# The last batch's value products: fp32 replaced by three fp32r passes

### What does this kernel compute?

```python
B, T, C = (8, 512, 256); HID = 4 * C
...
kk = jnp.einsum('btc,hc->bth', xk, Wck)
kk = jnp.square(jax.nn.relu(kk))
kv = jnp.einsum('bth,ch->btc', kk, Wcv)
rkv = jax.nn.sigmoid(jnp.einsum('btc,oc->bto', xr, Wcr)) * kv
return x + rkv
...
x = x + 0.5 * _L0_ffn_ref(_layernorm(x, axis=-1), L0_ffn_W, L0_ffn_b, L0_ffn_ids, L0_ffn_weights)
```

### What does the change do?

For the last batch alone, `kk` and the weight are each split into an fp32r high part and an fp32r remainder, and each fp32 product becomes three fp32r ones. ACT writes the square of each key block twice, rounded into `kk_hi` and in place into `kk`; DVE subtracts. ACT copies the weight into `wcv_hi` at the end of the iteration of batch 6, and DVE subtracts in the iteration of batch 7. The high parts lie over tiles that have been read by then (`y1s_2` to `y1s_5`, two of `x1`); the low parts lie in place of `kk` and `wcv_sb`. ACT's order for the last batch changes too: a block's two squares stand between the relus, and the channel gate comes after all squares. On DVE the first four key remainders come before the two halves of `add_second(6)`, the other four behind them.

```diff
+        kk_hi, kk_lo = in_place_of(f"y1s_{EARLY[0]}", "kk_hi", [P, HB, T]), in_place_of("kk", "kk_lo", [P, HB, T])
+        wcv_hi = [in_place_of(f"x1_{b % X1}", f"wcv_hi_{i}", [P, HB // 2, C]) for i, b in enumerate((LAST - 2, LAST - 1))]
+        wcv_lo = in_place_of("wcv_sb", "wcv_lo", [P, HB, C])
...
+                dst = by_tiles(last_bank(LAST_KV, j), j)[:, t - LAST_PARTS[j][0], :]
+                tok = slice(t * P, (t + 1) * P)
+                if t == 0 and 0 in part:
+                    pe.wait_ge(s_wcv_lo, 1)
                 for n in part:
+                    high = wcv_hi[n // (HB // 2)][:, n % (HB // 2), :]
                     if t == 0:
-                        pe.wait_ge(sq_done, HB * LAST + n + 1)
-                    last = nc.tensor.matmul(by_tiles(last_bank(LAST_KV, j), j)[:, t - LAST_PARTS[j][0], :], kk[:, n, t * P:(t + 1) * P], wcv_sb[:, n, :],
-                                            start=n == 0, stop=n == HB - 1)
+                        pe.wait_ge(kk_hi_done, n + 1)
+                    nc.tensor.matmul(dst, kk_hi[:, n, tok], high, start=n == 0, stop=False)
+                    nc.tensor.matmul(dst, kk_hi[:, n, tok], wcv_lo[:, n, :], start=False, stop=False)
+                    if t == 0:
+                        pe.wait_ge(kk_lo_done, n + 1)
+                    last = nc.tensor.matmul(dst, kk_lo[:, n, tok], high, start=False, stop=n == HB - 1)
...
+            def last_key_parts(n):
+
+                act.wait_ge(relu_done, HB * LAST + n + 1)
+                nc.scalar.activation(kk_hi[:, n, :], kk[:, n, :], ACT.Square).then_inc(kk_hi_done, 1)
+                key_square(LAST, n)
+
+            def last_weight_high():
+                act.wait_ge(s_wcv, 1)
+                act.wait_ge(xs_done, BANKS * LAST)
+                for i in range(2):
+                    last = nc.scalar.activation(wcv_hi[i][:, :, :], wcv_sb[:, i * HB // 2:(i + 1) * HB // 2, :], ACT.Copy)
+                last.then_inc(s_wcv_hi, 1)
...
+                if e == LAST:
+                    break
                 key_square(e, 0)
...
+                if e == LAST - 1:
+                    last_weight_high()
                 if has(f):
                     h2_of(f)
                     past_ck(f)
                     key_input_high(f)
                     past_cr(f)
+            key_relu(LAST, 4)
+            for n in range(HB - 5):
+                last_key_parts(n)
+                key_relu(LAST, n + 5)
+            for n in range(HB - 5, HB):
+                last_key_parts(n)
+            channel_gate(LAST)
             for j in range(len(LAST_PARTS)):
                 last_high(j)
...
+            def last_weight_rest():
+                dve.wait_ge(s_wcv_hi, 1)
+                for i in range(2):
+                    some = slice(i * HB // 2, (i + 1) * HB // 2)
+                    last = nc.vector.tensor_tensor(wcv_lo[:, some, :], wcv_sb[:, some, :], wcv_hi[i][:, :, :].bitcast(F32), ALU.subtract)
+                last.then_inc(s_wcv_lo, 1)
+
+            def last_key_rest(n):
+                dve.wait_ge(kk_hi_done, n + 1)
+                dve.wait_ge(sq_done, HB * LAST + n + 1)
+                nc.vector.tensor_tensor(kk_lo[:, n, :], kk[:, n, :], kk_hi[:, n, :].bitcast(F32), ALU.subtract).then_inc(kk_lo_done, 1)
...
-                elif has(e - 1):
+                else:
                     second_rest(e - 1)
+                    last_weight_rest()
+                    for n in range(HB // 2):
+                        last_key_rest(n)
                 if has(e - 1):
                     add_second(e - 1, 0)
                     add_second(e - 1, 1)
...
                 if e == LAST:
+                    for n in range(HB // 2, HB):
+                        last_key_rest(n)
                     break
```

More of the change, by code:

```diff
@@ L136, in build @@
         kk = sb("kk", [P, HB, T])
+        kk_hi, kk_lo = in_place_of(f"y1s_{EARLY[0]}", "kk_hi", [P, HB, T]), in_place_of("kk", "kk_lo", [P, HB, T])
+        wcv_hi = [in_place_of(f"x1_{b % X1}", f"wcv_hi_{i}", [P, HB // 2, C]) for i, b in enumerate((LAST - 2, LAST - 1))]
+        wcv_lo = in_place_of("wcv_sb", "wcv_lo", [P, HB, C])
+        assert HB // 2 * C == NT * C and HB * T == (B - 4) * NT * C
         wck_raw = kk[:, 0:CH * HID // T, :].rearrange("p n t -> p (n t)").rearrange("p (h o) -> p h o", h=CH)
@@ L193, in build @@
         xcr_hi_done, xcr_lo_done, s_wcr_hi, s_wcr_lo = (sem(n) for n in ("xcr_hi_done", "xcr_lo_done", "s_wcr_hi", "s_wcr_lo"))
+        kk_hi_done, kk_lo_done, s_wcv_hi, s_wcv_lo = (sem(n) for n in ("kk_hi_done", "kk_lo_done", "s_wcv_hi", "s_wcv_lo"))
         relu_done, sq_done, thr_done = sem("relu_done"), sem("sq_done"), sem("thr_done")
```

### What did one profiled run look like?

The page is one execution under the profiler, slowest core; times in us unless marked ns, Lnnn a source line. Parts: engine busy times, 40 slices in busy tenths (PEclk is TensorE's granted clock), DMA queues, the critical chain, the costliest instruction groups (busy, mean ns, idle before and its releaser), DMA issues. The chain is left out here.

```text
span 434.2 us, 6241 instructions
## 1 busy us (share of the span) xinstructions
PE 419.3 (97%) x2042; PEld 336.1 (77%) x2042; DVE 380.5 (88%) x779; ACT 305.9 (70%) x573; POOL 179.1 (41%) x164
## 2 busy tenths in 40 slices
PE   8989988989999999999999999999999999999996
PEld 8855865668868887798769886888779876988985
DVE  3989989999999999999999999999999999976235
ACT  1158977896689677994789668967797478945420
POOL 1545053626281646344462728154643346033011
PEclk9999999999999999999999999999999999999998
DMA  6991010001000200011000200010001000000101
GB/s 209 385 396 54 2 48 0 2 2 51 0 0 2 97 2 1 0 51 48 2 0 26 74 0 2 0 51 0 2 0 49 2 0 2 30 19 1 49 2 49
DMA packets 15971, 18.52 MB, mean 43 GB/s; under 512 B 1082, under 2 KB 13634, under 8 KB 15938
## 3 DMA queue, kind: packets, MB, share of 16 engines
q1 hardware_dynamic: 14538, 17.05, 11.1%
q10 hardware_dynamic: 1400, 1.07, 0.8%
HBM read 13.92 MB, written 4.19 MB: 42 GB/s over the span
## 5 line engine op out<-in xcount | busy, mean ns | idle before, releaser
L477 PE MATMUL pair<-wcv_sb,kk 128*128 128x256 f32 x448 | 100.4, 380 | 0.0
L477 PEld LDWEIGHTS pair<-wcv_sb,kk 128*128 128x128 f32 x448 | 83.8, 190 | 11.3 <-ACT kk L717 0.6
L1282 POOL TENSOR_TENSOR x2b<-xs,bias_bc 128x512 f32<-128x512 f32 (+1 forms) x16 | 20.1, 1256 | 92.4 <-DVE xs L1100 48.6
L451 PE MATMUL pair<-xck_hi,wck_hi 128*128 128x512 f32 x128 | 54.3, 424 | 0.0
L455 PE MATMUL pair<-xck_lo,wck_hi 128*128 128x512 f32 x128 | 50.6, 395 | 0.0
L452 PE MATMUL pair<-xck_hi,wck_lo 128*128 128x512 f32 x128 | 50.6, 395 | 0.0
L713 ACT ACTIVATE kk<-pair 128x512 f32<-128x512 f32 x64 | 36.4, 591 | 20.0 <-PE pair L455 19.8
L1282 POOL TENSOR_TENSOR x<-x,bias_bc 128x512 f32<-128x512 f32 x14 | 18.1, 1295 | 63.4 <-DVE rwkv L1016 36.3
L1322 POOL TENSOR_TENSOR xs<-x,xa 128x512 f32<-128x512 f32 x16 | 20.4, 1274 | 44.9 <-DVE xa L1022 44.3
L717 ACT ACTIVATE kk<-kk 128x512 f32<-128x512 f32 x64 | 35.9, 626 | 0.0
L1262 POOL TENSOR_TENSOR rstd_x<-vare_x,nhalf 128x4 f32<-128x4 f32 (+2 forms) x26 | 30.1, 1157 | 8.9 <-DVE vare_x L876 7.4
(11 more groups left out here) (159 smaller groups left out, 1069.3 us busy)
## 6 DMA issues: line engine op xcount, KB each, us to landing
x<-in_x_dram SPq DMA_DIRECT2D x8, 512.0 KB, 3.5
out_dram<-xs SPq DMA_DIRECT2D x15, 256.0 KB, 2.1
xt<-in_xt_dram SPq DMA_DIRECT2D x4, 512.0 KB, 7.5
work<-in_ffn_w_dram ACTq DMA_DIRECT2D x4, 256.0 KB, 4.1
work<-in_ffn_w_dram SPq DMA_DIRECT2D x4, 256.0 KB, 4.3
kk<-in_wck_dram SPq DMA_DIRECT2D x1, 1024.0 KB, 10.1
xs<-in_xt_dram SPq DMA_DIRECT2D x2, 512.0 KB, 11.2
wcv_sb<-in_wcv_dram SPq DMA_DIRECT2D x1, 1024.0 KB, 12.9
```

Of the source, the lines that this page charges most:

```text
L451: nc.tensor.matmul(key_bank(n), wck_hi[:, h, cols], xck_hi[:, h, :], start=h == 0, stop=False)
L477: last = nc.tensor.matmul(bank_of("kv", e, i)[:, t % TB * C:(t % TB + 1) * C], kk[:, n, tok:tok + P], wcv_sb[:, n, :], start=n == 0, stop= ...
L1282: nc.gpsimd.tensor_tensor(dst, tile, bias_bc[:, :].rearrange("p (a c) -> p a c", a=1).broadcast_to([P, tiles, C]), ALU.add).then_inc(done, 1)
```

### What were the times without the change?

| What | Value |
|---|---|
| Median of 3 runs | 436.53 us (435.98 to 436.53) |
| Profiled execution, its own time | 435.98 us |
| Its span | 434.2 us, TensorE clock granted 0.997 of full speed |
| TensorE matmuls busy | 419.3 us (97%), 2,042 records |
| DVE, ACT, POOL busy | 380.5 us, 305.9 us, 179.1 us |
| Last values (L492) | 64 records, starting from 411.9 to 427.6 us |

### What was expected?

The prediction took TensorE to bound the end: 64 fp32 records at 13.84 us become 96 fp32r products at 11.4 us, so 436.5 - 2.4 gives 434.1 us, range 433.1 to 435.4 us.

### What happened to the run time?

Change in run time: -0.39%.

| | Before | After |
|---|---|---|
| Median of 6 runs each, same chip | 436.47 us (435.98 to 436.57) | 434.62 us (434.40 to 434.94) |
| Profiled execution, its own time | 435.98 us | 434.92 us |
| Its span | 434.2 us | 433.1 us |

The ratio of the times is 0.9961, 95% interval 0.9948 to 0.9974: 1.85 us less by the medians.

What follows compares the result with a forecast made beforehand.

Steps and rivals of the forecast that it cites:

- The work beside the path: Last batch, ACT and DVE: squares end near 413 us, last low part there by about 413.9 us, needed at 414.6 us.
- the way to a slower kernel: Last batch's eight key blocks: late low parts cost TensorE 0.6 us each, 4.8 us added, 438.9 us; chance of slower 0.04.
- The give-back: TensorE's tail: two switches from fp32 to fp32r fall away and return about 0.2 us, offsetting the first turn's wait.

Runs made afterwards that it cites:

- Two passes: The changed kernel without the 32 fp32r products of the high key part times the weight's remainder; 431.29 us, ratio 0.9873 to the kernel before.

### Why was the prediction right?

**The main cause.** The kernel went from 436.47 to 434.62 us because TensorE, which has no slack at the end, does the last batch's 32 value products in less time as 96 fp32r products than as fp32. From the first of them to DVE's sum after the last, the traces show 16.01 us before and 13.85 us after. With the fp32 products put back and every other part of the change kept, the kernel took 436.76 us against 436.70 us for the kernel before on the same chip (ratio 1.0004, 0.9993 to 1.0014), and this stretch took 16.01 us again.

**The sum.** The prediction counted 13.84 us for the 32 fp32 products (64 records) and 11.4 us for 96 fp32r products at 0.119 us, so 2.4 us less. That held. Between the last products of the first two token tiles and the turn of these tiles (four transposes that wait for DVE's sum) TensorE has a filler, the value products of four key blocks (each 128 of the hidden 1,024) of the third tile. In a run with five blocks there, nothing waits, and the three stretches of value products take 422.62 - 415.18 = 7.44, 425.56 - 423.08 = 2.48 and 428.66 - 427.20 = 1.46 us, together 11.38 us. An fp32 product costs 13.84 / 32 = 0.43 us here, 3.6 times the 0.119 us of an fp32r one. The Trainium skill, FP8 and Floating Point Precision, section TensorE Precision Notes, gives four passes for true FP32; the trace agrees roughly by its price of 3.6, and doesn't show the passes themselves.

**The work beside the path.** The prediction had ACT's squares end near 413 us and DVE's last low part come 0.7 us before TensorE asks for it. Measured: squares over at 412.97 + 0.63 = 413.6 us in an execution in which TensorE is 1.1 us later, so 0.5 us earlier than forecast, and 1.26 us to spare. The weight copies (1.99 us on ACT) and the weight's remainder (2.35 us on DVE) fell into idle time, as forecast. So the way to a slower kernel, in which late low parts hold TensorE up by 0.6 us a key block, did not occur: no value product waited.

**The step that was off.** The prediction let the first turn wait 0.1 to 0.3 us for DVE, because TensorE's filler shrinks, and set against it 0.2 us that two switches from fp32 to fp32r, now gone, would give back, so that the full 2.4 us were left. TensorE's idle time there is 0.18 us, as forecast, but the wait costs 0.37 us: with one key block moved ahead of the turn the stretch from the first value product to the last sum fell from 13.85 to 13.48 us. The wait takes away the overlap of the turn's start with the end of the product before it as well, so that the turn starts 0.33 us later behind that product (0.45 against 0.12 us).

The give-back was not there. The rows on which it must rest are these, of the kernel before:

```profile
421.00 3.62 PE L492 MATMUL pair<-wcv_sb,kk 128*128 128x256 f32 x16
424.26 0.47 PE L355 MATMUL pair<-ffn_hi,x2t_hi 128*128 128x256 f32 x1
424.57 0.28 PE L355 MATMUL pair<-ffn_lo,x2t_hi 128*128 128x256 f32 x1
```

The first fp32r product is followed by the next after 0.31 us instead of 0.12 us. But the 16 fp32 records ahead of it fill only 424.26 - 421.00 = 3.26 us of starts, and at 0.216 us each they take 3.46 us: the last one still ran. In the chain the twelve products of that adapter product take 1.43 us before and 1.42 us after. The other switch stands behind the last value product, where DVE's sum doesn't wait for it. What was gained beside the values, where the first turn doesn't wait, is 0.05 us at that turn, 0.50 us in the chain before and 0.45 us after, and 0.01 us in the twelve products.

So of 13.84 - 11.38 + 0.05 + 0.01 = 2.53 us, which the run without the wait gained, the wait took 0.37 us, and 2.16 us were left, not 2.4. One reading was a little off too: the old filler is given as 1.77 us, and its 8 records at 0.216 us are 1.73 us; the new one took the forecast 1.42 us.

**From 2.16 us to the median.** The medians differ by 1.85 us, and the interval of the ratio, 0.0026 to 0.0052 of 436.47 us, is 1.1 to 2.3 us; 2.16 us lies within it. The forecast of 434.1 us stands 0.5 us under the measured 434.62 us: about 0.2 us are the step above, and the rest is not told apart from the spread of the kernel's start (last section).

### What carries over to other kernels?

Where TensorE sets the end, three fp32r passes over split operands instead of one fp32 product save about a sixth of the products' time (13.84 to 11.4 us here), if the splitting fits into idle time of the other engines. The low part times the low part is left out by it, and no run here measured the accuracy. Before such a change, read when each remainder is there and when TensorE asks for it. A faster engine outruns what its filler was covering: if work stands between two steps only to hide a sum on another engine, size it again after the change (one key block more was worth 0.37 us in the trace here). And read a small gain from the stretch that changed, as the spans of two single executions also hold the spread of the start.

### What did the runs show of the hardware?

The start of the kernel took up to 1.43 us longer in one of the five traces than in another, in code that is the same in all of them; the change is worth 2.16 us. TensorE begins with 80 records of matmuls on a constant. Their number in the windows from 5 to 8 us, and their total time, in the five traces:

| Kernel | Records, 5 to 8 us | All 80 | Next matmul starts |
|---|---|---|---|
| Before | 28 | 10.71 us | 12.77 us |
| After | 16 | 12.02 us | 14.08 us |
| fp32 products put back | 16 | 12.14 us | 14.20 us |
| Two passes | 20 | 11.56 us | 13.61 us |
| Five key blocks ahead | 25 | 11.05 us | 13.11 us |

The timelines' rows for before and after (start, us, what):

```profile
2.13 10.71 PE L328 MATMUL pair<-ident 128*128 128x128 f32 x80 [2.13 <-POOL h L1258]
```

```profile
2.12 12.02 PE L334 MATMUL pair<-ident 128*128 128x128 f32 x80 [2.12 <-POOL h L1313]
```

TensorE takes 6 to 7 records per us at first and about 10 from 8 to 11 us on. What differs is the moment at which the pace rises, at about 5 us in the kernel before and at about 8 us in the kernel after. 1.31 us between before and after at 14 us are 1.14 us at 25 us, where TensorE waits for DVE in both (1.22 and 1.05 us), and 1.08 us at the last values. The granted clock reads 1.00, the 2.4 GHz level, in all of these windows, so that row doesn't name the cause, and no run here was made to find it. The Trainium skill, TensorE: Matmul & The Clock Gate, section What's actually happening, says that the array starts throttled and that the point at which it speeds up varies between runs of one kernel; the different moments in these traces fit that, though the five are of different kernels and the moments lie up to 3 us apart, more than the ±500 ns given there.

The trace with five key blocks ahead is a case of its own: against the changed kernel it is 0.97 us early at 13.11 us and 2.08 us late at the last values. These rows, of this trace and then of the changed kernel, show where it fell behind:

```profile
26.09 2.09 PE L342 MATMUL pair<-ident,normed 128*128 128x128 f32 x8 [2.36 <-DVE normed L981]
```

```profile
25.60 1.43 PE L342 MATMUL pair<-ident,normed 128*128 128x128 f32 x8 [1.05 <-DVE normed L981]
```

TensorE idled for 2.36 us, waiting for DVE (why DVE was late there is left open), and the clock granted behind that was 0.76 of full speed from 26 to 27 us, 0.50 (the 1.2 GHz level) from 27 to 29 us and 0.53 from 29 to 30 us, then 1.00 again. The changed kernel idled there for 1.05 us and kept 1.00. The trace is 0.49 us behind the changed kernel at these transposes and 2.00 us behind at the same transposes of the next batch (61.82 against 59.82 us), so this spell cost about 1.5 us.

From 60 us to the last values all five traces keep their distances within 0.1 us: the kernel before is 1.14 us ahead of the kernel after at the start of this time and 1.08 us at its end. So the weight's split and the first squares and subtractions, which fall into it, did not hold TensorE up.
